# Norm roots for two groups at once, other shares of normalising and of the quads in a fused conv and expert kernel

**Trace summary.** How to read it: one execution, slowest core, us unless ns; L and a number is a source line. 1 busy time by engine, 2 the same in 40 slices (tenths; PEclk the granted TensorE clock), 3 DMA queues, 4 the chain that set the end, 5 groups by cost and what they waited for, 6 DMA issues and landing times.

```text
span 1141.5 us, 41905 instructions; the slowest of 8 cores (1131.7 to 1141.5 us)
## 1 busy us (share of the span) xinstructions
PE 631.3 (55%) x16033; PEld 507.3 (44%) x16033; DVE 907.5 (80%) x2095; ACT 765.4 (67%) x1561; POOL 746.1 (65%) x1790
## 2 busy tenths in 40 slices
PE   0075464454454564664554466357678876766362
PEld 0064453454444453554453344256667764443221
DVE  5899999999999999999999995569999971111183
ACT  2799899899899899899899897345656532100010
POOL 3998898899899899899899893146666651000000
PEclk9967767767776576576566655578988888988797
DMA  8966645646646646546646600156666639999999
GB/s 279 309 226 223 223 150 224 223 151 223 224 150 223 216 157 223 206 169 223 223 150 224 224 4 3 18 96 132 134 125 136 139 98 269 305 312 314 277 342 337
DMA packets 70098, 225.04 MB, mean 197 GB/s; under 512 B 4300, under 2 KB 8268, under 8 KB 69772
## 3 DMA queue, kind: packets, MB, share of 16 engines
q1 hardware_dynamic: 58156, 187.77, 48.2%
q0 software_dynamic: 4608, 16.78, 8.8%
q10 hardware_dynamic: 7136, 17.83, 4.5%
HBM read 196.15 MB, written 26.08 MB: 195 GB/s over the span
## 4 chain that ended last, share of the span: by engine, by line
POOL 50%; issue 14%; DVE 10%; PE 10%; DMA 9%; ACT 4%; ACTq 1%; POOLq 1%; DVEq 0%; SPq 0%
POOL arena_g L1131 37%; DMA arena_w<-weight 6%; DVE arena_g L1009 3%; PE ps L533 2%; PE ps L713 2%; DVE arena_g L1097 1%; POOL arena_s L1113 1%; POOL arena_s L1116 1%; POOL arena_s L1120 1%; DVE arena_w L1019 1%; POOL arena_s L1114 1%; POOL arena_s L1123 1%; ACT arena_g L774 1%; POOL arena_s L1122 1%; POOL arena_s L1118 1%
## 5 line engine op out<-in xcount | busy, mean ns | idle before, releaser
L547 PE MATMUL ps<-arena_g,arena_w 64*64 64x128 f32 x3584 | 191.2, 389 | 214.0 <-POOL arena_g L1131 108.0
L547 PEld LDWEIGHTS ps<-arena_g,arena_w 64*64 64x64 f32 x3584 | 172.1, 204 | 231.7 <-issue 231.6
L1131 POOL TENSOR_SCALAR arena_g<-arena_w,arena_s 128x128 f32<-128x128 f32 x538 | 236.8, 463 | 8.2 <-POOL arena_s L1123 8.2
L1131 POOL TENSOR_SCALAR arena_g<-arena_g,arena_s 128x128 f32<-128x128 f32 x538 | 237.1, 463 | 4.1 <-POOL arena_s L1123 3.4
L533 PE MATMUL ps<-arena_g,arena_w 32*32 32x128 f32 x9216 | 177.6, 344 | 99.1 <-issue 42.4
L533 PEld LDWEIGHTS ps<-arena_g,arena_w 32*32 32x32 f32 x9216 | 136.9, 119 | 138.5 <-issue 126.6
L774 ACT ACTIVATE arena_g<-arena_g,arena_s 128x128 f32<-128x128 f32 x418 | 168.0, 485 | 40.9 <-POOL arena_s L1123 32.0
L774 ACT ACTIVATE arena_g<-arena_w,arena_s 128x128 f32<-128x128 f32 x418 | 168.5, 489 | 15.6 <-POOL arena_s L1123 15.5
L931 DVE BATCH_NORM_STATS2 arena_s<-arena_w 128x6 f32<-128x256 f32 x512 | 169.9, 410 | 9.2 <-DMA arena_w<-rest_tiles 9.2
L931 DVE BATCH_NORM_STATS2 arena_s<-arena_g 128x6 f32<-128x256 f32 x512 | 169.7, 409 | 1.1 <-DMA arena_g<-rest_tiles 1.1
L965 DVE BATCH_NORM_STATS2 arena_s<-arena_w 128x6 f32<-128x512 f32 x224 | 136.3, 671 | 0.2 <-issue 0.2
(11 more groups left out here) (153 smaller groups left out, 1171.1 us busy)
## 6 DMA issues: line engine op xcount, KB each, us to landing
arena_g<-rest_tiles SPq DMA_DIRECT2D x28, 2048.0 KB, 12.9
arena_w<-rest_tiles SPq DMA_DIRECT2D x27, 2048.0 KB, 9.1
arena_w<-weight SPq DMA_DIRECT2D x32, 1024.0 KB, 13.2
arena_g<-own_x POOLq DMA_DIRECT2D x31, 512.0 KB, 5.6
out<-arena_g ACTq DMA_DIRECT2D x31, 512.0 KB, 14.2
arena_w<-own_tiles SPq DMA_DIRECT2D x4, 2048.0 KB, 8.9
arena_g<-own_tiles SPq DMA_DIRECT2D x4, 2048.0 KB, 10.7
m_scratch<-arena_w SPq DMA_DIRECT2D x16, 512.0 KB, 3.1
```

Of the source, the lines that this page charges most:

```text
L547: last = pe.matmul(half[2 * S * c:2 * S * c + 2 * S, at:at + 2 * COLS - 1:2], both[rows, j * QUADS + q, :], z[g % 2][rows, :, :, (4 * q + ...
L1131: last = pool.tensor_scalar(home(n)[:, k, :, :], raw(n)[:, k, :, :], ln_r[i][:, s:s + 1], ln_nmr[i][:, s:s + 1], ALU.mult, ALU.add)
```

**Starting point.**

| what | value |
| --- | --- |
| time of the profiled execution | 1143.09 us |
| its span on the slowest core (0), and on the fastest | 1141.5 us, 1131.7 us |
| granted TensorE clock, mean, cores 0 to 7 | 0.736 to 0.758 of full speed |
| busy in the span: VectorE, ScalarE, GpSimd, TensorE | 907.5, 765.4, 746.1, 631.3 us |
| busy from 500 to 600 us, of 100: VectorE, ScalarE, GpSimd, TensorE | 96.97, 90.05, 89.98, 57.09 us |
| one unit normalised: GpSimd (L1131), ScalarE (L774) | 463 ns, 485 to 489 ns |
| eviction of 4 quads, of 3 quads (L740) | 1856 ns, 1434 ns |
| eviction of the fourth quad alone (L750), its square (L764) | 581 ns, 631 ns |
| share of GpSimd in the chain that ended last | 50% |

**Computes.**

```python
def _ln_c(v, eps=1e-6):            # over the 128 channels of each point
    m = jnp.mean(v, axis=1, keepdims=True); s = jnp.var(v, axis=1, keepdims=True)
    return (v - m) / jnp.sqrt(s + eps)

y = jnp.einsum('bchw,ckh->bckw', _ln_c(x), P)
y = lam[0] * y
y = jnp.where(y >= 0, y, 0.2 * y)
mean = jnp.mean(y, axis=(0, 2, 3))
var = jnp.mean(jnp.square(y), axis=(0, 2, 3)) - jnp.square(mean)
yn = (y - mean[None, :, None, None]) * jax.lax.rsqrt(var + 1e-5)[None, :, None, None]
x = x + gamma * yn + beta          # per channel
```

**Modification.** The groups of the first chunk are still treated one by one; from group 4 on, root, reciprocal and Newton step are worked out once for a batch of two groups, on 64 columns in place of 32. The buffers of statistics and scalars hold two groups each, in a ring of 2 in place of 3. VectorE takes a group's image statistics two groups ahead of its normalising in place of one, and where no batch closes it first finishes the odd step's quads. The shares of normalising become 18 (GpSimd), 14 (ScalarE) and 0 (VectorE), and ScalarE counts a quad in every fourth step in place of every second. Waits follow the new counts.

```diff
 COUNT = 256.0
 TOTAL = float(B_ALL * HW)
 
-LN_RING = 3
+LN_RING = 2
 GI = 4
 JC = 2
 GPC = GB // GI
 NGROUPS = B_ALL // GI
 UNITS = GI * KW
 LNW = GI * KW
+NBATCHES = GPC + (NGROUPS - GPC) // 2
 W1_RING, W2_RING = 3, 3
 M_RING = 11
 
 SHARES_FIRST = {"P": 14, "A": 14, "D": 4}
-SHARES = {"P": 17, "A": 13, "D": 2}
+SHARES = {"P": 18, "A": 14, "D": 0}
 
 def own(g):
...
     return per[0] * min(max(g, 0), rest) + per[1] * max(g - rest, 0)
 
+def batch_of(u):
+
+    return u if u < GPC else GPC + (u - GPC) // 2
+
+
+def members(v):
+
+    return [v] if v < GPC else [2 * v - GPC, 2 * v - GPC + 1]
+
+
+def ahead(u):
+
+    return [i for i in range(u + 1, NGROUPS) if (i - 1 if i <= GPC else max(i - 2, GPC - 1)) == u]
+
+
 def dve_quads(m):
 
-    return QG - m % 2
+    return QG - (m % 4 == 3)
 
 def quads_before(m):
 
     return sum(dve_quads(i) for i in range(max(m, 0)))
+
+
+def act_before(m):
+
+    return max(m, 0) // 4
 
 def share(u, which):
...
         gate_b_col = sb("gate_b_col", [P, 1])
         gwt = sb("gwt", [P, E])
 
-        arena_s = sb("arena_s", [P, 1088])
+        arena_s = sb("arena_s", [P, 1216])
         small_at = {"s": 0}
 
         def piece(n):
             a = small_at["s"]
             small_at["s"] += n
-            assert small_at["s"] <= 1088
+            assert small_at["s"] <= 1216
             return arena_s[:, a:a + n]
 
-        ln_st = [piece(3 * LNW).rearrange("p (s t) -> p s t", t=3) for _ in range(LN_RING)]
-        ln_sd = [piece(LNW) for _ in range(2)]
-        ln_r0 = [piece(LNW) for _ in range(2)]
-        ln_var = piece(LNW)
-        ln_t = piece(LNW)
-        ln_nr = piece(LNW)
-        ln_r = [piece(LNW) for _ in range(LN_RING)]
-        ln_nmr = [piece(LNW) for _ in range(LN_RING)]
+        ln_st = [piece(6 * LNW).rearrange("p (s t) -> p s t", t=3) for _ in range(LN_RING)]
+        ln_sd = piece(2 * LNW)
+        ln_r0 = piece(2 * LNW)
+        ln_nr = piece(2 * LNW)
+        ln_r = [piece(2 * LNW) for _ in range(LN_RING)]
+        ln_nmr = [piece(2 * LNW) for _ in range(LN_RING)]
+
+        def scalars(u):
+            v = batch_of(u)
+            at = members(v).index(u) * LNW
+            return ln_r[v % LN_RING][:, at:at + LNW], ln_nmr[v % LN_RING][:, at:at + LNW]
 
         y_st = [piece(GROUPS * QG * 6).rearrange("p (g q h t) -> p g q h t", g=GROUPS, q=QG, h=2) for _ in range(2)]
...
         @block.scalar
         def _(act):
 
-            def root(u):
-                wait_for(act, ln_stats, u + 1)
-                act.activation(ln_sd[u % 2][:, :], ln_st[u % LN_RING][:, :, 2], ACT.Sqrt, bias=eps_col[:, :],
+            def root(v):
+                n = len(members(v)) * LNW
+                wait_for(act, ln_stats, v + 1)
+                wait_for(act, ln_ndone, 2 * v)
+                act.activation(ln_sd[:, 0:n], ln_st[v % LN_RING][:, 0:n, 2], ACT.Sqrt, bias=eps_col[:, :],
                                scale=1.0 / P).then_inc(ln_rooted, 1)
 
             def evict(m):
...
                 if count == QG:
                     return
                 here = evicted(m)[:, :, count * COLS:512]
-                wait_for(act, v_last, (m + 1) // 2)
+                wait_for(act, v_last, act_before(m + 1))
                 if own(g):
                     act.activation(here.rearrange("p w (b k) -> p w b k", k=KW), quad_all(g, t * QG + count), ACT.Square,
                                    accum_out=sum_q[g % 2][:, t:t + 1]).then_inc(y_act, 1)
...
                 if GPC <= u < NGROUPS + GPC:
                     evict(2 * (u - GPC))
                     square(2 * (u - GPC))
-                if u + 1 < NGROUPS:
-                    root(u + 1)
+                if u < NGROUPS - 1 and u == members(batch_of(u))[-1]:
+                    root(batch_of(u) + 1)
                 if u < NGROUPS:
                     normalise(u, 1)
                 if u == 2:
...
                     wait_for(dve, late_here[i - 2], 16 * (g + 1))
 
             def stats(u, half):
-                st = ln_st[u % LN_RING]
-                wait_normed(dve, u - LN_RING + 1)
+                v = batch_of(u)
+                at = members(v).index(u) * LNW
+                st = ln_st[v % LN_RING][:, at:at + LNW, :]
+                wait_for(dve, ln_ndone, 2 * (v - LN_RING + 1))
                 wait_loaded(u, half)
                 for b in (2 * half, 2 * half + 1):
                     for k in range(0, KW, 2):
                         s = b * KW + k
                         last = dve.bn_stats(st[:, s:s + 2, :].rearrange("p k t -> p (k t)"),
                                             raw(GI * u + b)[:, k:k + 2, :, :].rearrange("p k q j -> p q j k"))
-                if half == 1:
+                if half == 1 and u == members(v)[-1]:
                     last.then_inc(ln_stats, 1)
 
-            def invert(u):
-                wait_for(dve, ln_rooted, u + 1)
-                wait_for(dve, ln_ndone, 2 * (u - 1))
-                dve.reciprocal(ln_r0[u % 2][:, :], ln_sd[u % 2][:, :]).then_inc(ln_first, 1)
+            def invert(v):
+                n = len(members(v)) * LNW
+                wait_for(dve, ln_rooted, v + 1)
+                wait_for(dve, ln_ndone, 2 * v)
+                dve.reciprocal(ln_r0[:, 0:n], ln_sd[:, 0:n]).then_inc(ln_first, 1)
 
             def normalise(u):
-                i = u % LN_RING
+                r, nmr = scalars(u)
                 units = share(u, "D")
                 if units:
-                    wait_for(dve, ln_ndone, 2 * u + 2)
+                    wait_for(dve, ln_ndone, 2 * batch_of(u) + 2)
                     wait_home(dve, u)
                     for b, k in units:
                         n, s = GI * u + b, b * KW + k
-                        last = dve.tensor_scalar(home(n)[:, k, :, :], raw(n)[:, k, :, :], ln_r[i][:, s:s + 1],
-                                                 ln_nmr[i][:, s:s + 1], ALU.mult, ALU.add)
+                        last = dve.tensor_scalar(home(n)[:, k, :, :], raw(n)[:, k, :, :], r[:, s:s + 1],
+                                                 nmr[:, s:s + 1], ALU.mult, ALU.add)
                     last.then_inc(norm_dve, 1)
 
             def finish(m):
...
             stats(0, 1)
             invert(0)
             for u in range(NGROUPS + GPC + 1):
-                if u + 1 < NGROUPS:
-                    stats(u + 1, 0)
-                    stats(u + 1, 1)
-                if u > GPC:
+                closes = u < NGROUPS - 1 and u == members(batch_of(u))[-1]
+                if u > GPC and not closes:
+                    finish(2 * (u - GPC) - 1)
+                for i in ahead(u):
+                    stats(i, 0)
+                    stats(i, 1)
+                if u > GPC and closes:
                     finish(2 * (u - GPC) - 1)
                 if u < NGROUPS:
                     normalise(u)
-                if u + 1 < NGROUPS:
-                    invert(u + 1)
+                if closes:
+                    invert(batch_of(u) + 1)
                 if GPC <= u < NGROUPS + GPC:
                     finish(2 * (u - GPC))
                 if u == 2:
...
             for a in (t_mean, t_msq, t_m2, t_sum, w_mean, w_msq, w_m2):
                 pool.memset(a[tuple([slice(None)] * len(a.shape))], 0.0).then_inc(f_zero, 1)
 
-            def refine(u):
-
-                i = u % LN_RING
-                r0, st, done = ln_r0[u % 2][:, :], ln_st[i], 5 * u
-                wait_for(pool, ln_first, u + 1)
-                pool.tensor_scalar(ln_var[:, :], st[:, :, 2], 1.0 / P, EPS_C, ALU.mult, ALU.add).then_inc(ln_step, 1)
-                pool.tensor_tensor(ln_t[:, :], r0, r0, ALU.mult).then_inc(ln_step, 1)
+            def refine(v):
+
+                n = len(members(v)) * LNW
+                r0, st, done = ln_r0[:, 0:n], ln_st[v % LN_RING][:, 0:n, :], 5 * v
+                var, t, nr = ln_nr[:, 0:n], ln_sd[:, 0:n], ln_nr[:, 0:n]
+                wait_for(pool, ln_first, v + 1)
+                if v >= LN_RING:
+                    wait_normed(pool, members(v - LN_RING)[-1] + 1)
+                pool.tensor_scalar(var, st[:, :, 2], 1.0 / P, EPS_C, ALU.mult, ALU.add).then_inc(ln_step, 1)
+                pool.tensor_tensor(t, r0, r0, ALU.mult).then_inc(ln_step, 1)
                 wait_for(pool, ln_step, done + 2)
-                pool.tensor_tensor(ln_t[:, :], ln_t[:, :], ln_var[:, :], ALU.mult).then_inc(ln_step, 1)
+                pool.tensor_tensor(t, t, var, ALU.mult).then_inc(ln_step, 1)
                 wait_for(pool, ln_step, done + 3)
-                pool.tensor_scalar(ln_t[:, :], ln_t[:, :], 0.5, -1.5, ALU.mult, ALU.add).then_inc(ln_step, 1)
+                pool.tensor_scalar(t, t, 0.5, -1.5, ALU.mult, ALU.add).then_inc(ln_step, 1)
                 wait_for(pool, ln_step, done + 4)
-                pool.tensor_tensor(ln_nr[:, :], r0, ln_t[:, :], ALU.mult).then_inc(ln_step, 1)
+                pool.tensor_tensor(nr, r0, t, ALU.mult).then_inc(ln_step, 1)
                 wait_for(pool, ln_step, done + 5)
```

(36 more changed lines are left out.)

**After the run.** The kernel now needs 1.3% less time.

The changed kernel takes 1125.22 us (median of 4 runs, 1120.68 to 1126.68), the kernel before 1139.39 us beside it (median of 4, 1138.63 to 1141.81). The ratio is 0.9867, interval 0.9849 to 0.9886: faster by 14 us. The profiled execution (1120.68 us, span 1118.3 us on core 6) is the fastest of the four, so the traces lie further apart (1143.09 to 1120.68 us, 22.4 us) than the medians do.

The account below looks back on a forecast made before the run. GpSimd was taken to bound the convolution stage; a chunk would fall by 2.3 us to about 40.3 us, and 14 to 15 chunks at 2 us each give 28 us: 1112 us, range 1102 to 1128.

Parts of the forecast that it names:

- the mechanism of the gain: Convolution stage: two of four refinements per chunk leave GpSimd, one 0.44 us unit per group is added, 3 us less.
- GpSimd was the bound: Convolution stage before the change: GpSimd runs without a gap longer than 0.24 us, 42.67 us a chunk, VectorE close behind.
- the sums of the engines: Convolution stage, work per chunk after the change: GpSimd 39.7 us, VectorE 39.3 us, ScalarE near 38.5 us.
- the price of the late loads: VectorE's image statistics run one group earlier, while data still land: likeliest 0.3 us a chunk, up to a few us.
- the hand-overs: Roots of two groups pass through three nearly equally full engines in turn: 0.6 us a chunk allowed.
- The rival account: Convolution stage: the chain from statistics over root, reciprocal and refinement loses the gain; chunks near 41 us; no chance given.

**Why the prediction was right, and where half of the gain went.**

The forecast was 1112 us, from 1102 to 1128 us; the kernel takes 1125.22 us, in the range but near its end. The direction was right, and so was the mechanism of the gain. The size was half: about 28 us were forecast and 14 us measured.

**Right: GpSimd was the bound, and batching the roots frees it.** A chunk (16 images) lasted 42.67 us on GpSimd, which ran it without a gap over 0.24 us. With the new shares and quads put into the old kernel, without batching, GpSimd got more work and the kernel took 1162.16 us; with batching alone it took 1125.83 us. So the whole measured gain is that of batching, and the main cause of it is that GpSimd has two refinements of 3.14 us a chunk in place of four of 2.73 us.

**Nearly right: the sums of the engines.** The forecast had 39.7 us a chunk for GpSimd and 39.3 us for VectorE. A chunk in which VectorE never waits lasts 39.48 us and shows 39.1 us of work on GpSimd and 39.48 us on VectorE. So the order was the other way round: VectorE is the fullest engine of the changed kernel, and it is the one that waits for the loads.

**Wrong: the price of the late loads.** In each chunk two groups of images are loaded late, and the forecast put 0.3 us a chunk on VectorE's waiting for them, some 4 us in all. This is the step that failed. When VectorE took the statistics of the late groups from weights that are already on the core, with all loads still running, the mean chunk (from one adding up of the statistics to the next, over all cores) fell from 40.83 to 39.95 us and the kernel from 1125.22 to 1110.58 us: 0.9 us a chunk, and 14.6 us of the kernel's time, hang on VectorE's waits for late loads. That is 10 us more than the forecast had, of the 13 us by which it missed, and the main cause of the missing half.

**About right in size, for another reason: the hand-overs.** The forecast allowed 0.6 us a chunk for passing the roots of two groups through three nearly full engines. With the load waits gone the mean chunk is still 0.47 us above the undisturbed 39.48 us. But it is not the roots: VectorE's reciprocals wait 0.0 us there, and what is left are waits of its convolution statistics, mostly for ScalarE's evictions.

**Two kinds of waits.** The issues of the late loads of three chunks in the changed kernel, on the queue of core 6 (start us, us):

```profile
139.06 3.00 SPq L437 DMA_DIRECT2D arena_g<-rest_tiles  x2
...
424.34 0.92 SPq L437 DMA_DIRECT2D arena_g<-rest_tiles  x2
...
468.79 0.92 SPq L437 DMA_DIRECT2D arena_g<-rest_tiles  x2
```

For the second of them VectorE asks at 433.19 us, 8.85 us after the issue and as forecast, and waits nothing, as the first load of the pair lands after 8.7 us. For the first of them it asks at 149.64 - 1.93 = 147.71 us, 8.65 us after the issue, and the load needs 10.5 us:

```profile
149.64 5.32 DVE L959 BATCH_NORM_STATS2 arena_s<-arena_g 128x6 f32<-128x256 f32 x16 [1.93 <-DMA arena_g<-rest_tiles]
```

Seven chunks of this core wait 0.9 to 2.2 us in this way, 10.0 us together. In them VectorE asks 7.7 to 8.7 us after the issue, and the load lands after 8.8 to 10.5 us: the distance from issue to use has become shorter than the landing. Two more chunks wait over 3 us, 7.0 us together; there VectorE asks 5.7 and 5.3 us after the issue. These have another start, seen in the chain of waits of the changed kernel on core 6 (start us, us, what):

```profile
463.27 1.89 PE ps L557 x95
465.16 2.91 issue
468.07 0.66 PE ps L557 x5
...
468.79 8.93 DMA arena_g<-rest_tiles
...
477.81 0.25 DVE arena_s L959
```

TensorE stops for 2.91 us with five matmuls of a chunk's last step left, waiting for nothing that the profile shows. The late load of the chunk after next goes to the place this step frees, so it is issued late, at 468.79 us. It lands after 8.93 us, no later than others, but VectorE has asked for it meanwhile. Timeline of VectorE, the end of that wait:

```profile
477.81 5.32 DVE L959 BATCH_NORM_STATS2 arena_s<-arena_g 128x6 f32<-128x256 f32 x16 [3.30 <-DMA arena_g<-rest_tiles]
```

Cores 0 and 2 show the same pause before the same five matmuls (1.99 and 1.72 us) and waits of 3.51 and 3.96 us. Such pauses are in the kernel before too, and they have not grown: the idle time by issue ahead of the one-quad matmuls of cores 0, 2 and 6 was 42.4, 100.9 and 87.4 us before and is 80.8, 69.5 and 72.6 us after. Before, VectorE asked for late data some 19 us after its issue (447.28 less 428.59), so a late issue cost nothing. That TensorE's pause is what lengthens some of the waits to over 3 us is read from the trace; no run took the pause away, and the run with resident statistics removed both kinds of waits at once.

**Not foreseen: the start.** The first batch of two has to wait for the second of its loads and for both groups' statistics. The first adding up comes 4.6 us later than before, and GpSimd's waits for the reciprocal in the first 110 us grew on core 6 (us in total, times, longest; before, then after):

```profile
POOL arena_s L1113 <- DVE arena_s L939: 19.2, 3, 15.0
POOL arena_s L1148 <- DVE arena_s L968: 26.0, 3, 14.9
```

With batching alone the first adding up was late as well (median 127.1 us), with shares and quads alone it was not (122.3 us).

**The shares and quads bring nothing on top.** They shorten the undisturbed chunk from 40.5 to 39.5 us, but the mean only from 40.97 to 40.83 us. With the old shares and quads VectorE waits 10.7 us for the late loads, with the new ones 17.6 us (slowest core of each), so part of what the faster loop gains in work it loses in waits; where the rest goes was not settled. With ScalarE counting a quad in every second step as before, the changed kernel takes 1124.92 us, the same within the intervals: there ScalarE is the full engine, and the slack given to VectorE is spent waiting for it. The rival account, that the long chain from statistics to refinement itself costs the missing half, foretold no change when the late groups' statistics come from the resident weights, and that brought 14.6 us; it also foretold 1132 us or more for the run at 1124.92 us.

Summed up for the traces: 13 chunks of 1.62 us less are 21 us, the last two chunks give some 2 us more, the start takes 4.6 us, and the stage's last adding up comes 18.6 us earlier. The profiled executions are 22.4 us apart and the medians of the whole kernel 14 us: the traces are those of a long execution before and of the shortest after. So the shares above are read from a pair of executions that shows more gain than the medians, and where that difference lies was not settled.

**What to carry to other kernels.**

When a bottleneck engine is relieved, write down for each transfer how long after its issue its reader will ask for it, before and after. Here that distance fell from 19 us to 8.85 us with a first load that needs 7.8 to 10.5 us, and half of the possible gain, 14.6 of 29 us, went into it. And where two engines end up nearly equally full, as here at 39.1 and 39.5 us a chunk, a wait of one is hardly made up: price the small, irregular pauses that the old kernel hid.

**What the runs showed of the hardware.**

TensorE pauses for up to 6.15 us with no releaser in the profile, at places that are the same on several cores and shift slowly. Near 195, 235, 275, 315 and 355 us, once a chunk, it stopped for 0.9 to 2.5 us with 6, 15, 25, 34 and 44 matmuls of a step left, on cores 2 and 6 alike, and half a chunk later for longer (3.8 to 4.9 us with 10, 19 and 29 left). The Trainium skill, Runtime: NRT & Kernel Launch, section Instruction fetch mechanics, tells of instructions fetched in blocks of 256 and of a cost of crossing a block that is mostly hidden. A chunk has 768 matmuls and as many weight loads, 6 x 256 instructions, beside a few for waits, so blocks of that size would give such a slow shift; but the pauses show here as idle time of TensorE, and no run tested their cause.

GpSimd's small operations grow little with their width: a refinement on 64 columns took 3.14 us and one on 32 columns 2.73 us, hand-over included.
